# One gather of expert results in each head of an attention loop, in place of two in each of eight heads

## What was changed

The loop of GpSimd runs over the head whose V slot becomes free, from 0 to 14, in place of the head whose V is loaded. It copies V as long as there is a head to load, and gathers one tile behind each wait; the last tile follows the fifteenth without a wait of its own. The waits ahead of the thirteen copies ask for the same values as before.

```diff
-            for h in range(RING, HEADS):
-                pool.wait_ge(pv_done, (h - 2) * NCH)
-                copy_v(h, h % RING)
-                for t in range(2 * (h - RING), min(2 * (h - RING) + 2, NT)):
-                    gather_result(t)
+            for h in range(HEADS - 1):
+                pool.wait_ge(pv_done, (h + 1) * NCH)
+                if h + RING < HEADS:
+                    copy_v(h + RING, h % RING)
+                gather_result(h)
+            gather_result(NT - 1)
```

## What the kernel has to compute

```python
S, HID, HEADS, HEAD_DIM, E, I = 2048, 256, 16, 16, 8, 176
xn = layernorm(x)                                  # no scale, no shift
q, k, v = rope(xn @ Wq.T + bq), rope(xn @ Wk.T + bk), xn @ Wv.T + bv   # rope on q and k alone
# keys: the first ceil(0.1 S) = 205 positions and the last S / 4 = 512
attn = softmax(where(kept, q @ k.T / sqrt(HEAD_DIM), lowest))
a = (attn @ v) @ Wo.T + bo
logits = xn @ router_w.T
top_vals, top_idx = top_k(logits, 2)
expert, weight = top_idx[:, 0], softmax(top_vals)[:, 0]
f = down[expert] @ (silu(gate[expert] @ xn) * (up[expert] @ xn))       # for each token
out = x + a + weight * f
```

## The kernel as it stood

| what | before |
|---|---|
| median of 3 runs (lowest, highest) | 390.1 us (389.61, 390.16) |
| the profiled execution's own time, its span | 390.13 us, 388.3 us |
| granted clock of TensorE over the span | 1.0 |
| busy over the span: PE, DVE, ACT, POOL | 95%, 83%, 70%, 17% |
| 243.40 to 259.40 us, two gathers in it: PE, POOL busy | 16.00, 3.78 us |
| 291.30 to 307.30 us, no gather in it: PE, POOL busy | 16.00, 0.35 us |
| last gather: start | 250.12 us |
| ACT copies head 14's PV result (L1298): start | 359.24 us |

### One profiled run, no edit

The page is one execution under the profiler, slowest core; times in us unless marked ns, Lnnn a source line. Parts: engine busy times, 40 slices in busy tenths (PEclk is TensorE's granted clock), DMA queues, the critical chain, the costliest instruction groups (busy, mean ns, idle before and its releaser), DMA issues.

```text
span 388.3 us, 12245 instructions
## 1 busy us (share of the span) xinstructions
PE 368.6 (95%) x4646; PEld 194.5 (50%) x4646; DVE 321.8 (83%) x549; ACT 270.3 (70%) x537; POOL 65.5 (17%) x82
## 2 busy tenths in 40 slices
PE   0899999999999999999999999999999999998896
PEld 0665566776665444444444444444454454542275
DVE  5779789997768898888988989889888988884576
ACT  2534577564437788887888878888888888888910
POOL 5002745332000033030330312300000000000000
PEclk9999999999999999999999999999999999999999
DMA  7999656756212113131321312302112022075726
GB/s 238 405 373 236 143 150 189 230 163 174 65 55 72 54 49 74 31 99 28 78 70 32 99 36 68 85 20 72 48 30 67 9 72 56 21 187 106 125 55 216
DMA packets 30920, 42.53 MB, mean 110 GB/s; under 512 B 10724, under 2 KB 25700, under 8 KB 30048
## 3 DMA queue, kind: packets, MB, share of 16 engines
q1 hardware_dynamic: 29000, 36.71, 33.1%
q0 software_dynamic: 1872, 5.11, 5.7%
HBM read 27.75 MB, written 13.67 MB: 107 GB/s over the span
## 4 chain that ended last, share of the span: by engine, by line
PE 85%; DMA 6%; SPq 3%; ACT 2%; DVE 2%; issue 2%; DVEq 0%; ACTq 0%
PE ps L735 20%; PE ps L713 18%; PE ps L653 17%; PE ps L601 7%; PE ps L528 5%; PE ps L614 5%; PE ps L772 4%; DMA softmax_sums<-o_st 2%; DMA bqk<-bqk_in 2%; PE ps L639 2%; PE ps L517 1%; PE ps L587 1%; PE ps L626 1%; PE ps L510 1%; DMA k_op<-k_parts 1%
## 5 line engine op out<-in xcount | busy, mean ns | idle before, releaser
L1025 DVE TENSOR_REDUCE mx<-ps 128x1 f32<-128x717 f32 x232 | 197.7, 898 | 26.2 <-PE ps L653 25.9
L735 PE MATMUL ps<-q_op,k_op 98*32 98x512 bf16 (+1 forms) x1472 | 129.2, 381 | 2.8 <-ACT wqk L1307 0.7
L1307 ACT ACTIVATE probs<-ps 128x512 f32<-128x512 f32 x192 | 103.3, 598 | 13.9 <-PE ps L735 12.0
L653 PE MATMUL ps<-k_op,q_op 96*32 96x512 bf16 (+1 forms) x1856 | 111.0, 315 | 0.6 <-DVE mx L1025 0.3
L653 PEld LDWEIGHTS ps<-k_op,q_op 96*32 96x32 bf16 x1856 | 51.6, 96 | 54.2 <-issue 22.4
L735 PEld LDWEIGHTS ps<-q_op,k_op 98*32 98x32 bf16 (+1 forms) x1472 | 42.0, 95 | 66.4 <-ACT probs L1307 16.8
L713 PE MATMUL ps<-probs,v_op 128*32 128x512 f32 x384 | 50.5, 595 | 0.2 <-ACT o_st L1298 0.2
L1307 ACT ACTIVATE dn<-ps 77x512 f32<-77x512 f32 x64 | 34.5, 597 | 10.3 <-PE ps L735 10.3
L1307 ACT ACTIVATE gu<-ps 128x512 f32<-128x512 f32 x64 | 34.5, 598 | 9.0 <-PE ps L735 9.0
L457 POOL COPY v_op<-v_all 128x192 f32<-128x192 f32 x16 | 7.0, 444 | 198.1 <-PE ps L713 198.1
L1307 ACT ACTIVATE wqk<-ps 128x512 f32<-128x512 f32 x64 | 33.5, 599 | 8.2 <-PE ps L735 8.2
(11 more groups left out here) (127 smaller groups left out, 365.9 us busy)
## 6 DMA issues: line engine op xcount, KB each, us to landing
q_parts<-parts SPq DMA_DIRECT2D x12, 256.0 KB, 2.5
sorted_results<-ys SPq DMA_DIRECT2D x23, 128.0 KB, 2.3
q_op<-q_parts SPq DMA_DIRECT2D x15, 192.0 KB
gu<-gu_in SPq DMA_DIRECT2D x1, 2816.0 KB, 12.7
tab<-tab_in SPq DMA_DIRECT2D x1, 2048.0 KB, 12.2
sorted_rows<-xn SPq DMA_DIRECT2D x4, 512.0 KB, 6.4
out<-x_sb SPq DMA_DIRECT2D x8, 256.0 KB, 2.4
q_op<-q_parts SPq DMA_DIRECT2D x15, 128.0 KB
```

Source lines behind the costliest of these rows:

```text
L653: ins = pe.matmul(ps[r:r + CW, at + c0:at + c0 + n], q_op[slot][0:KR, P * t + r:P * t + r + CW], k_op[slot][0:KR, c0:c0 + n], start=True, ...
L735: ins = pe.matmul(bank(4 + u % RING)[r:r + w, :], k_op[k][:, c0 + r:c0 + r + w], q_op[k][:, QB * b:QB * b + QB], start=True, stop=True)
L1025: dve.tensor_reduce(mx[:, slot, t:t + 1], ps[:, at:at + NK], AX.X, ALU.max).then_inc(max_reduced, 1)
L1307: act.activation(prob[c][0:rows, QB * b:QB * b + QB], bank(4 + u % RING)[0:rows, :], ACT.Exp, scale=SCALE).then_inc(exp_done, 1)
```

## Measured

The edit cost 1.9% of the run time.

The changed kernel took 398.33 us, the median of 10 runs (395.3 to 399.67), against 390.23 us of the kernel before, also of 10 runs (389.17 to 394.37): 8.1 us more, a ratio of 1.019 with a 95% interval of 1.0154 to 1.0226. The range had ended at 393.2 us.

A forecast was written before the change was run, and what follows sets the result against it. TensorE was taken to bound the heads. Additions 7.35 us late, less 4.51 and 0.52 us idle, gave 2.3; less 0.3 slack, 2.0 us: 390.1 + 2.0 = 392.1 us, range 391.1 to 393.2.

The forecast's parts named there:

- Nothing to gain or lose in the heads: In the heads: TensorE is busy 16.00 of 16.00 us with or without gathers, so spreading them gives and costs nothing.
- The path at the end: After head 14: additions start 7.35 us late, the last reciprocal 2.3 us late, and the kernel's end moves by 2.0 us.
- VectorE's idle time of 4.51 and 0.52 us: Before head 14's reciprocal and the last head's: this idle time takes up part of the additions' 7.35 us delay.
- the 0.3 us by which the last divisions used to be ahead of TensorE: At the output projection's second half: slack of 0.3 us, first block divided by 377.7 us, start near 378.0.
- The later load of head 14's softmax sums: At the end, behind the gathers' packets: this load hides in the same wait.
- The issue of the last gather: On GpSimd after head 14's last PV product: gather 14 starts at about 359.35 us, gather 15 at about 361.2.
- The landing: Last gather, issue to landing: 3.8 us (2.8 to 6.2 in similar gathers), so additions start at about 365.0 us.

## Review

### Why the prediction was wrong

The measured time is 8.1 us above that of before, the forecast was 2.0 us. The direction and the path were right; two sizes on this path failed, the landing of the last gather above all, and one cost was not in the sum. In the profiled executions the end came 9.1 us later: the 2.0 us that were forecast, 1.4 us by a later issue of the last gather, 3.1 us by its slower landing and 2.5 us by the lower clock behind the gap (rounded).

- **Nothing to gain or lose in the heads: nearly right.** Before, TensorE was busy for 16.00 of 16.00 us of a head with and without gathers. In the changed kernel the copies of V, one in each head, follow each other at 15.95 to 15.98 us, but for one distance of 16.65 us, and the last copy comes 0.4 us later than before. Then TensorE waited 1.28 us in place of 0.42 for the negated maxima of head 15. With the gathers spread out and none at the end the kernel took 391.62 us against 389.96 us (ratio 1.0033) and that wait was 1.79 us. Whether the gather that moved to 344 us, among SyncE's loads of heads 0 to 7, lengthens it is not shown; in another profile with that gather the wait was 0.58 us.
- **The path at the end: right.** The sixteen additions wait for all gathers; behind them come the reciprocal of head 14's sums, the last reciprocal, the last divisions and the second half of the output projection. VectorE's idle time of 4.51 and 0.52 us ahead of the two reciprocals was used up as said, and so were the 0.3 us by which the last divisions used to be ahead of TensorE. The later load of head 14's softmax sums did hide in the wait.
- **The issue of the last gather: 1.4 us off.** It was put at 361.2 us and came at 362.64. The mark used for the end of head 14's PV products, ScalarE's copy at 359.24 us, was too late: with the pair of last gathers alone moved to the end, GpSimd went off at 358.60 us while ScalarE's copy came at 359.10. Against that worked a head 15 that began 1.2 us later and PV products at its start that took 1.86 us in place of 1.03, at a granted clock of 0.54.
- **The landing: the main step that failed.** It was taken from gathers of the expert stage, at 3.8 us. Here it took 6.9 us, because the pair is issued right behind SyncE's loads of the attention output and reciprocal sums of heads 8 to 13. From 361 to 366 us no packet of a gather ran. Without these loads the last gather landed 2.9 us after its issue, and the kernel took 392.8 us (ratio 1.0054). The prediction asked what the gathers' packets would do to a later load of the softmax sums, and not what SyncE's loads would do to the gathers. With the later issue and the slower landing the additions start at 369.57 us, 11.9 us late and not 7.35, and the second half of the projection starts 6.5 us late. The range, too, stopped at a landing of some 5 us, though the gathers it was taken from reached 6.2; by the same sum 6.2 us gives an estimate of 394.5 us, still 3.8 us short.
- **The clock: a term that was missing.** The gap that the wait opens in TensorE's work was taken at its own length. It was 4.19 us long, and after it the second half took 9.56 us in place of 7.04, at a granted clock of 0.50 until 389 us. With matmuls put into the gap it took 7.17 us, and the kernel 396.9 against 398.47 us beside it; the intervals of these two times overlap, so the clock's price in the whole time is known only roughly.

The main cause of the 8.1 us is thus the pair of gathers behind head 14's last products, whose landing the additions of VectorE await in front of the last divisions. The kernel of before with that pair alone moved took 397.87 us (ratio 1.0163); the changed kernel with no gather at the end, 391.62 us.

The Trainium skill, DMA: Bandwidth & Descriptors, section "Issuing engines are not separate DMA queues", says that transfers issued by sync, scalar or gpsimd run on the same 16 DMA engines. The trace agrees: 6.9 us with SyncE's loads in flight, 2.9 us without them. The same page, section "Queues, rings and completion order", has each engine take turns between its queues packet by packet. By that rule the gathers would have had a share from 362.6 us on (without the loads, the first packets of the first of the pair ran 1.3 to 1.8 us after its issue at 358.69 us, and in the changed kernel it was issued at 360.76), but the trace has none before 366 us, so here the measurement decides. On the clock, the Trainium skill, TensorE: Matmul & The Clock Gate, section "What's actually happening", gives an idle TensorE the lower level of 1.2 GHz; the granted clock of 0.50 from 383 to 389 us, from within the gap of 4.19 us on, agrees.

### What to carry to other kernels

Work that is off the critical path for eight heads can be spread only as far as its consumer's start allows: read when the consumer is ready (here 357.65 us) and count back from there, landing included. Take the landing from the stretch in which the transfer will be issued, with all that another engine has queued by then, and not from a quieter stage. And where a new wait opens a gap in TensorE's work, price what comes after the gap as well: here gaps of 3.8 to 4.6 us were followed by matmuls that took 1.7 to 3 us longer.

### What the runs showed that was not expected

- A gather on the software queue got no packet through for about 4 us while SyncE's queue held large loads, and then 96 packets ran within 3 us. The same happened a head earlier: the gather issued at 344.09 us, among SyncE's loads of heads 0 to 7, landed 9.8 us after its issue, the thirteen before it 2.8 to 4.0 us after theirs. With no gather at the end, the one issued at 343.50 us took 11.0 us. No engine was waiting for either of them.
- The lower clock does not follow from the length of one wait alone. A wait of 1.28 us at head 15 was followed by a granted clock of 0.54 from 358.5 to 360.5 us in the changed kernel; with no gather at the end, a wait of 1.79 us at the same place was followed by 1.00; in a second profile of the changed kernel a wait of 1.79 us was followed by 0.50 (361 to 363 us). What tells these apart stays open.
- The copies of V behind heads 10 and 11 lie 16.65 us apart (295.26 to 311.91 us) with a gather between them, against 15.95 us before. TensorE waited 0.6 us more there for a load of K. In the other profiles with a gather there the distance was 16.31 to 16.67 us, and 16.08 us with the pair alone at the end, without one. That the gather delayed that load was not tried by itself.
